# Constant matrix passes put into TensorE's waits in a two-layer decoder kernel

## The diff under test

`spare_passes` issues `count` matmuls of a constant 128x128 bf16 block (the identity) against 512 columns of the same constants into a PSUM bank; nothing reads what they write. They are put into TensorE's program at these places: 6 ahead of each round with b < 0, and 8 ahead of two rounds at the end, in the first self-attention; 64 and 48 in the first experts, after the counting of places and after the last group; 10 at the head and 12 ahead of each of two rounds in the second self-attention, and the same in the second cross-attention; 10, 20 and 8 in the last router. Some stand behind a wait of their own. The first cross-attention and the last experts are as before.

```diff
--- before.py
+++ after.py
@@ -227,6 +227,13 @@
     dve.tensor_tensor(o[:, :, 0:4], a2[:, :, :, 0], c2[:, :, :, 1], ALU.subtract).then_inc(done, 1)
     dve.tensor_tensor(o[:, :, 4:8], c2[:, :, :, 0], a2[:, :, :, 1], ALU.add).then_inc(done, 1)
 
+
+
+def spare_passes(pe, n, bank, count):
+
+
+    for _ in range(count):
+        pe.matmul(bank, n.CB[:, BI:BI + 128], n.CB[:, 0:BANK], start=True, stop=True)
 
 
 def self_attention0(nc, w, n):
@@ -416,6 +423,13 @@
                 pe.matmul(bank[7][:, T:T + C], CT[:], WO[:], start=True, stop=True).then_inc(y_ps, 1)
 
             for b, r in ROUNDS:
+                if b < 0:
+                    if b == -2 and r == 0:
+                        pe.wait_ge(s["xn"], 1)
+                    spare_passes(pe, n, bank[r], 6)
+                if b == B and r < 2:
+                    pe.wait_ge(p_done, 4 * B)
+                    spare_passes(pe, n, bank[r], 8)
                 if there(b):
                     score(b, r)
                 done = 4 * b + r - 1
@@ -1070,6 +1084,7 @@
                                          start=True, stop=True)
                 last.then_inc(y_ps, 1)
 
+            spare_passes(pe, n, bank[5], 64)
             rows_across(0)
             gate_up(0), gate_up(1)
             rows_across(1), rows_across(2)
@@ -1078,6 +1093,8 @@
                 if g + 2 < NG:
                     gate_up(g + 2)
                 down(g)
+            pe.wait_ge(hT, NG)
+            spare_passes(pe, n, bank[2], 48)
 
         @n.block.vector
         def _(dve):
@@ -1367,12 +1384,16 @@
                 pe.wait_ge(cT, b + 1)
                 pe.matmul(bank[7][:, T:T + C], CTX[:], WO[:], start=True, stop=True).then_inc(y_ps, 1)
 
+            spare_passes(pe, n, bank[5], 10)
             across(0)
             pe.wait_ge(loaded, 64)
             project(0)
             across(1)
             project(1)
             for b in range(-2, B + 2):
+                if b < 0:
+                    pe.wait_ge(v_rows, 2)
+                    spare_passes(pe, n, bank[6], 12)
                 if there(b):
                     scores(b, 0)
                 if there(b - 1):
@@ -1652,6 +1674,9 @@
                 pe.wait_ge(xT, hf + 1)
                 pe.matmul(bank[4 + hf], WQ[:], XT[:, half_cols(hf)], start=True, stop=True).then_inc(q_ps, 1)
             for b in range(-2, B + 1):
+                if b < 0:
+                    pe.wait_ge(xT, 2)
+                    spare_passes(pe, n, bank[6], 12)
                 if there(b + 2):
                     scores(b + 2)
                 if there(b):
@@ -1794,6 +1819,7 @@
 
         @n.block.tensor
         def _(pe):
+            spare_passes(pe, n, bank[4], 10)
             for b in range(B):
                 pe.wait_ge(s["xn"], b + 1)
                 last = pe.transpose(bank[b // 4][:, (b % 4) * T:(b % 4 + 1) * T], XN[:, b], n.CF[:, CI:CI + 128])
@@ -1804,7 +1830,9 @@
                 pe.wait_ge(xta, b // 4 + 1)
                 last = pe.matmul(bank[2][:, b * E:(b + 1) * E], n.XTA[:, b * T:(b + 1) * T], WR[:], start=True, stop=True)
             last.then_inc(l_ps, 1)
+            spare_passes(pe, n, bank[4], 20)
             count_places(pe, n, SEL, bank[3], selected).then_inc(pos_ps, 1)
+            spare_passes(pe, n, bank[4], 8)
             pe.wait_ge(parts, 4)
             for b in range(B):
                 last = pe.transpose(psb[0:96, b * T:(b + 1) * T], WS[:, b], n.CB[:, BI:BI + 128])
```

## What the kernel has to compute

```python
n = _layernorm
x = x + _L0_attn_ref(n(x), ...)            # 64 heads of 8 under four masks, a sink in the softmax
x = x + _L0_xattn_ref(n(x), ctx_768, ...)  # 16 heads of 64, low-rank weights, 73 text and 4 image keys
x = x + _L0_ffn_ref(n(x), ...)             # 32 experts, one per token, 40 places each:
    buf = zeros(E * C + 1, H).at[slot].set(xt)
    y = (silu(buf @ w_gate) * (buf @ w_up)) @ w_down
    xt + where(accepted, y[slot] * gate, 0)
x = x + _L1_attn_ref(n(x), ...)            # 16 heads of 8, rotary, causal
x = x + _L1_xattn_ref(n(x), ctx_768, ...)  # 16 heads of 8, 77 keys
x = x + _L1_ffn_ref(n(x), ...)             # 32 experts, 4 per token, and a shared one
```

## The kernel as it stood

| what | value |
|---|---|
| median of 3 runs | 654.5 us (648.33 to 654.73) |
| the profiled execution's own time | 657.56 us |
| span of its records | 655.8 us |
| mean granted TensorE clock | 0.856 |
| TensorE busy | 509.7 us, 78% of the span, 4226 matmuls |
| VectorE, ScalarE, GpSimd busy | 322.8, 224.3, 117.1 us |

### Profiler output for the unedited kernel

One profiled execution on the slowest core, in us unless ns is written; L12 is line 12 of the kernel. 1 busy time (PEld: TensorE's weight loads), 2 busy tenths in 40 slices (PEclk: granted clock), 3 DMA queues, 4 the chain that ended last, 5 costly groups with the idle time before them and its releaser, 6 DMA issues. The chain is left out here.

```text
span 655.8 us, 10918 instructions
## 1 busy us (share of the span) xinstructions
PE 509.7 (78%) x4226; PEld 316.0 (48%) x4226; DVE 322.8 (49%) x757; ACT 224.3 (34%) x336; POOL 117.1 (18%) x105
## 2 busy tenths in 40 slices
PE   0499999977999999642815799856699735999995
PEld 0256555544564778531503466634466433444442
DVE  2768888725345665240215634421557244445553
ACT  1145545540466545134300124422255512222121
POOL 5200000001002222033453223232422110000000
PEclk9889999995899999955955869976589955999999
DMA  7900000000003900002011200002000050011101
GB/s 232 254 1 2 1 3 2 1 1 1 9 1 95 286 6 1 3 3 64 10 49 41 58 3 3 3 17 56 13 2 1 1 110 0 12 36 37 36 24 33
DMA packets 41547, 24.81 MB, mean 38 GB/s; under 512 B 15507, under 2 KB 38445, under 8 KB 41400
## 3 DMA queue, kind: packets, MB, share of 16 engines
q1 hardware_dynamic: 40156, 22.43, 13.5%
q0 software_dynamic: 768, 0.87, 0.5%
q10 hardware_dynamic: 576, 0.85, 0.4%
HBM read 19.48 MB, written 3.29 MB: 35 GB/s over the span
## 5 line engine op out<-in xcount | busy, mean ns | idle before, releaser
L315 ACT ACTIVATE a_P<-a_ps 128x1536 f32<-128x1536 f32 x32 | 46.5, 1452 | 53.3 <-PE a_ps L387 53.3
L1902 ACT ACTIVATE e_SG<-e_ps 128x512 f32<-128x512 f32 x34 | 20.3, 597 | 73.9 <-PE e_ps L1917 73.9
L1963 DVE TENSOR_TENSOR e_HU<-e_ps,e_SG 128x512 f32<-128x512 f32 x32 | 22.1, 692 | 42.0 <-PE e_ps L1928 42.0
L1928 PE MATMUL e_ps<-e_HW,W 128*128 128x512 f32 x64 | 32.6, 593 | 0.7 <-DVE e_HW L1966 0.7
L1917 PE MATMUL e_ps<-XTA,W 128*128 128x512 f32 x64 | 32.7, 592 | 0.0
L1916 PE MATMUL e_ps<-XTA,W 128*128 128x512 f32 x64 | 32.6, 592 | 0.0
L1244 ACT ACTIVATE a_PT<-a_ps 128x1024 f32<-128x1024 f32 x16 | 16.4, 1024 | 43.2 <-PE a_ps L1336 43.2
L387 PE MATMUL a_ps<-a_QT,a_KZ 32*128 32x384 f32 x256 | 30.4, 545 | 0.0
L384 PE MATMUL a_ps<-CB 128*128 128x384 bf16 x128 | 26.8, 333 | 3.5 <-ACT a_P L315 3.5
L655 ACT ACTIVATE x_PT<-x_ps 77x512 f32<-77x512 f32 x32 | 18.1, 591 | 30.8 <-PE x_ps L732 30.8
L642 POOL TENSOR_TENSOR x_P<-x_P,x_RD 128x1168 f32<-128x1168 f32 x8 | 17.4, 2170 | 61.2 <-DVE x_RD L846 61.2
(11 more groups left out here) (319 smaller groups left out, 1088.7 us busy)
## 6 DMA issues: line engine op xcount, KB each, us to landing
W<-in_L_ffn_W SPq DMA_DIRECT2D x48, 64.0 KB, 2.0
WGU<-in_L_ffn_w_gate SPq DMA_DIRECT2D x8, 256.0 KB, 4.5
WGU<-in_L_ffn_w_up SPq DMA_DIRECT2D x8, 256.0 KB, 4.6
WD<-in_L_ffn_w_down SPq DMA_DIRECT2D x8, 256.0 KB, 5.5
SELF<-in_const_sel SPq DMA_DIRECT2D x1, 768.0 KB, 5.5
slots_scratch<-w_ZERO SPq DMA_DIRECT2D x1, 645.0 KB, 5.7
l_ROWS<-slots_scratch SPq DMA_DIRECT2D x2, 258.0 KB, 3.1
ld_half<-in_const_half ACTq DMA_DIRECT2D x1, 512.0 KB, 3.9
```

The source lines that it names most:

```text
L315: act.activation(P[:, r % 2].rearrange("p (g n) -> p g n", g=G), scores, ACT.Exp).then_inc(p_done, 1)
L1902: act.activation(SG[:, q], bank[q], ACT.Silu).then_inc(silu, 1)
L1928: pe.matmul(bank[6 + q], w2, HU[:, q] if type(u) is int and u < 2 else HW[:, q], start=start, stop=stop).then_inc(y_ps, 1)
L1963: dve.tensor_tensor(HU[:, q], bank[2 + q], SG[:, q], ALU.mult).then_inc(hu, 1)
```

## Timing with the edit

The kernel now needs 1.3% less time.

The changed kernel took 642.73 us (median of 4 runs, 642.55 to 644.62) beside 654.0 us for the kernel before: a ratio of 0.9867, 95% interval 0.9825 to 0.9908. Ratios here leave disturbed runs out, so they can differ a little from the ratio of two medians. The profiled execution took 642.55 us, with a span of 640.8 us and a mean granted clock of 0.938 instead of 0.856. The span fell by 15.0 us, the median by 11.3: the traced run of before was a long one (657.56 us).

What follows compares the result with a forecast made beforehand. The prediction took TensorE, where the change acts, to wait for other engines or a transfer and then work at half clock. Its gains less losses came to some 17 us together, giving 638 us, range 624 to 652.

Steps and rivals of the forecast that it cites:

- The price of a pass at half clock: One spare pass of 512 columns costs about 0.47 us at half clock, against 0.26 us at full clock.
- the two stretches that were cited beside it: 160 to 168 us and 464 to 472 us, where the granted clock is 0.50 before the change.
- Second self-attention: Lead-in gains 4 us, first projections falling from 3.75 to about 2; first sequences gain 5 and lose 2.5.
- Second cross-attention: Stage at half clock before the change gains 7 us, by the same ratio as the second self-attention's projections.
- Router and first products of the last experts: Last router together with the last experts' first products gains 6 us.
- The 64 passes ahead of the first experts' first products: First products gain 3 us; passes need 16.5 us in a 16.59 us wait but start at half clock: 2 lost.
- The 48 passes at the end of the first experts: They need 12.5 to 22.6 us in a wait of 16.68 that holds the barrier too: 1 us lost.
- First attention: Lead-in loses 2 and gains 3 us, tail loses 2.5; first cross-attention still starts at half clock after a 3.11 us hole.
- The feared other side: Clock stays down during passes: 64 overrun by 13 us, 48 by 6, short groups perhaps 8; about 680 us.

## Looking back

### Why the prediction came out as it did

The main cause of the measured outcome, 11.3 us less by the medians (654.0 to 642.73), is the granted clock: the passes keep it up in waits of the second layer and ahead of the first experts' products, and the work behind them runs at full speed. With the same 282 passes 16 columns wide instead of 512 the kernel took 649.74 us where the kernel before took 650.30, and the traced mean clock was 0.873 instead of 0.938. At an equal mean clock of 0.873 single runs of the two took 649.60 and 649.89 us with the narrow passes, and 649.42 to 649.82 without any: the added waits and instructions show no gain of their own there.

The forecast was 638 us, a gain of some 17, made of the terms below, which add up to 18. It went the right way by the right mechanism, and was too large; two of its steps missed by 3 us each. What each term gave is read from one trace of each kernel. The two differ by 15.0 us of span, some 3.6 of them because the traced run of the kernel before was that much longer than its median. The price of a pass at half clock came from a row at 376 us, outside the two stretches that were cited beside it, but the clock was half there too.

- **Second self-attention: 4 won in the lead-in, 5 in the first sequences, 2.5 lost to passes in the way.** In the trace the first projections fell from 3.75 to 1.96 us and the lead-in won 3.2 us, of which the 12 passes took 2.5 back. The loop fell from 55.14 to 49.15 us. That is the forecast for this trace, 8.1 us with the next stage's start. That it came out so was in part luck: in another trace of the changed kernel the clock fell during the first projections, which took 3.48 us, and in a wait of 1.62 us in the loop, which took 54.86. The stage up to the next one's start then took 94.81 us, against 87.13 in the first trace and 95.21 before.
- **Second cross-attention: 7 won. This step missed: 4.0.** It took the ratio of the two clocks for the whole start of the stage, but between the second and the third scores TensorE waits 2.91 us, and there the change has no passes. The clock fell, and the third and fourth scores with the work around them took 16.98 us as before (16.90). With 12 more passes in that wait they took 11.73, and 12.93 to 16.99 in other kernels without the 12. The stretch from 464 to 472 us, which the forecast had cited for its half clock, was thus the part that stayed at 0.50.
- **Router and first products of the last experts: 6 won. Missed too: 2.9.** The 10 passes ran at half clock (9 of them 4.05 us), which rose only as they ended and fell again at 523 us, so that the next 20 began at half clock (19 of them 5.90 us). From the transposes to the counting 1.4 us were won. The last experts' first product began at a full clock that fell during it (it was 0.97 and then 0.50 from 537 us on), behind a wait of 2.10 us at the barrier in which there are no passes.
- **The 64 passes ahead of the first experts' first products: 3 won, 2 lost by overrunning.** They overran nothing: they ended 1.59 us before the rows came. The stretch behind them fell by 2.4 us. They matter more than I had them: with the second layer's passes alone the kernel took 645.74 us, and with these 64 added 641.41 (ratios to the kernel before 0.9929 and 0.9872).
- **The 48 passes at the end of the first experts: 1 lost.** They are worth nothing either way: 645.45 us with them and the second layer's, 645.74 with the second layer's alone (ratios to the kernel before 0.9932 and 0.9929).
- **First attention: lead-in 1 won, tail 2.5 lost, nothing won behind it.** The lead-in won nothing (the first scores began at 34.17 us before and 34.20 after), the loop 0.7 us. The tail lost 2.4, and the first cross-attention's half-clock stretch took 14.8 us in every trace, with the 16 passes in the tail or without.

The feared other side, that the clock wouldn't rise during the passes so that they overrun at 0.47 us each, did not happen: it rose 1.9 to 5.1 us after the first pass of a group that began at half clock, and 62 of the 64 took 14.67 us.

On the clock the Trainium skill says, in "TensorE: Matmul & The Clock Gate", Part 1 (The HAM clock gate): "the default state is throttled, and activity releases the throttle." The traces agree in part: the clock was 0.50 behind long waits before and 1.00 with passes in them, but in the first cross-attention it stayed at 0.50 for 16 us in which TensorE was busy throughout. The same section of the Trainium skill says that the number of matmuls which run at the lower clock at a kernel's start differs from run to run. The traces show the like in the middle of a kernel: behind the wait of 1.62 us in the second self-attention the changed kernel's matmuls ran at full clock in one trace, and at half clock from 377 to 390 us in another.

What stays open: with the first layer's passes alone the kernel was slower, 656.69 us beside 651.88 (ratio 1.0046, 1.0003 to 1.0088), and in its trace the second layer began 1.4 us later than in that of the kernel before (350.94 and 349.59 us). Its runs fall into two groups, three of 648.40 to 649.30 us at a mean clock of 0.904 to 0.912 and nine of 654.88 to 658.40 at 0.890 to 0.896, so the clock parts them too; why most fell into the longer group is not shown. The parts don't add up to the whole, and no run says whether the first layer's passes move the moments at which the clock falls later on, or whether a few runs each were drawn from a wide spread.

### What to carry to other kernels

Where a profile shows TensorE busy at half clock behind a wait, wide passes in that wait can be worth it where the wait is long enough for them. A wait left uncovered between them and the work can undo it: one hole of 2.9 us cost up to 5 us behind it. Passes ahead of work that could already run delay it, as the 16 at the end of the first self-attention did by 2.4 us, so each group has to be priced by itself. And a kernel whose clock falls in short waits has a spread of its own (645 to 660 us for the kernel before), so one trace shows what can happen in a stage, not what does on average.

### What I had not expected of the hardware

TensorE worked at half clock for 16 us on end while busy throughout. In the first cross-attention, from 155.4 us on, the windows show a busy share of 1.00 and a clock of 0.50 up to 171 us, with tiles of 96x32, 32x128 and 96x128; the clock rose some 1.5 us after the 128x128 products of the keys had begun at 170.25. In all ten traces it rose only behind the start of these products, 1.4 to 4.6 us after it. The two windows are of the changed kernel, each of 1 us:

```profile
169.00:170.00 1.00, 1.00 (x2) 0.00 (x0) 0.00 (x0) 0.24 (x1) 0.00 (x0) 0.50 0.00 0
...
172.00:173.00 1.00, 1.00 (x5) 0.76 (x4) 0.27 (x1) 0.46 (x2) 0.00 (x0) 1.00 0.09 16
```

The clock that the records give for the start of the kernel isn't the one that TensorE ran at: they say 1.00 from 0 to 24 us, but the first six passes took 2.74 us from 14.65 us on, 0.46 us each, which is the time of half clock, and later ones about 0.24.
